# Order of work in the projection stage of a two-layer block: the first sums in the order of need, longer lags for the keys' norm, the first query weights split by the vector engine

## What was changed

The turn of the keys' norm moves in each engine's program: sum by DVE from stage 1 to 2, power by POOL from 2 to 4, scaling by DVE from 4 to 6, transposes by PE from 7 to 9, copy and store from 8 to 10; the square stays at 0, and the turns now reach into n = 4. In n = 0 the two last context sums and the low parts 5 and 6 of the context go behind later steps, and so does qk_w; ACT's high parts 5 and 6 go from s = 1 to s = 3. The low parts of the first four query weights are all made by DVE, where POOL made two. In n = 9 the query sums, the transposes, the evacuation, the scores and the mask move by one slot.

```diff
--- before.py
+++ after.py
@@ -71,7 +71,7 @@
     nc, x_in, mask0, mask1, ctx_t, l0_q, l0_k, l0_v, l0_o, q_norm, k_norm, f0_a, f0_b, f0_r, f0_keys,
     bias, ln_w, l1_q, l1_k, l1_v, l1_o, f1_p1, f1_s1, f1_p3, f1_s3, f1_p2, f1_s2, shift_l, shift_r, out,
 ):
-    q0_c = Chunks(None, "PDPD")
+    q0_c = Chunks(None, "DDDD")
     l0_c = Chunks(q0_c, "PPDDDPPP", GROUPS - 1)
     l0e_c = Chunks(l0_c, "PDDD")
 
@@ -409,7 +409,7 @@
         def k0_turn(n, slot, stage):
 
             t = 28 * (n - 1) + slot - stage
-            return t // 5 if 1 <= n <= 3 and t >= 0 and t % 5 == 0 and t // 5 < 16 else None
+            return t // 5 if 1 <= n <= 4 and t >= 0 and t % 5 == 0 and t // 5 < 16 else None
 
         def su_row(n, m_, t, u):
 
@@ -579,9 +579,9 @@
                                 su_store(n, summed(n, 5, u) - 1, 1, 1, u)
                             if s == 6:
                                 su_store(n, summed(n, 6, u), 1, 0, u)
-                    if 1 <= n <= 3:
+                    if 1 <= n <= 4:
                         for u in range(UNITS):
-                            i = k0_turn(n, 4 * s + u, 8)
+                            i = k0_turn(n, 4 * s + u, 10)
                             if i is not None:
                                 m_, b = k0_tile(i)
                                 sp.wait_ge(kt_out, i + 1)
@@ -676,9 +676,9 @@
             pool.wait_ge(op_low, RING)
             for n in range(SUS):
                 for s in range(STEPS):
-                    if 1 <= n <= 3:
+                    if 1 <= n <= 4:
                         for u in range(UNITS):
-                            i = k0_turn(n, 4 * s + u, 2)
+                            i = k0_turn(n, 4 * s + u, 4)
                             if i is not None:
                                 pool.wait_ge(k_eps, i + 1)
                                 if i >= 1:
@@ -689,10 +689,6 @@
                     g = STEPS * n + s + RING
                     if g < STEPS * SUS:
                         operand_low(pool, g)
-                    if n == SUS - 1 and s == 3:
-                        for c in range(4):
-                            if q0_c.pattern[c] == "P":
-                                low(pool, q0_c, 0, c, wq_slot(0, 1, c), wq_slot(0, 0, c))
 
             def square(s, b):
                 pool.wait_ge(q_out, s + 1)
@@ -823,7 +819,7 @@
                     if i in (0, 4):
                         act.wait_ge(su_dve, summed(0, 1, 3) if i == 0 else SUMS)
                     act.activation(k_sq[:, i % 2, :], k_raw[:, i, :], ACT.Square).then_inc(k_squared, 1)
-                i = k0_turn(n, slot, 8)
+                i = k0_turn(n, slot, 10)
                 if i is not None:
                     act.wait_ge(kt_mm, i + 1)
                     if i == 0:
@@ -847,7 +843,7 @@
                         for k in (2, 3, 4):
                             context_high(k)
                             operand_high(k)
-                    if n == 0 and s == 1:
+                    if n == 0 and s == 3:
                         context_high(5)
                         context_high(6)
 
@@ -1227,7 +1223,7 @@
             operand_low(dve, 2)
 
             def hook(n, slot):
-                i = k0_turn(n, slot, 1)
+                i = k0_turn(n, slot, 2)
                 if i is not None:
                     dve.wait_ge(k_squared, i + 1)
                     if i >= 1:
@@ -1237,7 +1233,7 @@
                     if i >= 1:
                         dve.wait_ge(k_rstd, i)
                     dve.tensor_scalar(sc0[:, 1, :], sc0[:, 0, :], EPS * P, None, ALU.add).then_inc(k_eps, 1)
-                i = k0_turn(n, slot, 4)
+                i = k0_turn(n, slot, 6)
                 if i is not None:
                     dve.wait_ge(k_rstd, i + 1)
                     k_own = heads4(k_raw[:, i, :])
@@ -1255,13 +1251,14 @@
                     if slot == 15:
                         for c in range(4):
                             lows(q0_c, 0, c, lambda q: wq_slot(0, q, c))
-                    if slot == 21:
+                    if slot == 20:
                         dve.wait_ge(op_low, STEPS * SUS)
                         q_sums(0)
                     if slot == 23:
+                        q_sums(1)
+                    if slot == 24:
                         qt_evac(0)
-                        q_sums(1)
-                    if slot == 25:
+                    if slot == 26:
                         masked(0)
 
             for n in range(SUS):
@@ -1278,11 +1275,14 @@
                         context_low(3)
                         weight_sum(0, 3)
                     if n == 0 and s == 2:
+                        context_low(4)
+                    if n == 0 and s == 3:
                         context_sum((), 2, x[:, 4:6, :], x[:, 6:8, :], x[:, 4:6, :], ALU.subtract)
                         context_sum((1,), 2, stg[:, 4:6, :], x[:, 2:4, :], stg[:, 2:4, :], ALU.subtract)
-                        context_low(4)
+                    if n == 0 and s == 4:
                         context_low(5)
                         context_low(6)
+                    if n == 0 and s == 6:
                         dve.wait_ge(small_loaded, 16 * 7)
                         dve.scalar_tensor_tensor(qk_w[:, :], qn_w[:, :], float(P) ** 0.5, kn_w[:, :], ALU.mult, ALU.mult).then_inc(qk_w_set, 1)
                     if n + 1 < SUS and s == 6:
@@ -1659,7 +1659,7 @@
                     for u in range(UNITS):
                         unit(n, s, u)
                         slot = 4 * s + u
-                        i = k0_turn(n, slot, 7)
+                        i = k0_turn(n, slot, 9)
                         if i is not None:
                             pe.wait_ge(k_hat, i + 1)
                             if i >= 2:
@@ -1676,9 +1676,9 @@
                                 q_mms(0, 0, 0, lambda kt: wait_lows(pe, q0_c, 0, kt, kt))
                             if slot == 20:
                                 q_mms(1, 1, 0, None)
-                            if slot == 22:
+                            if slot == 23:
                                 q_transposes(0, 0)
-                            if slot == 24:
+                            if slot == 25:
                                 scores0(0, 0, 0)
 
             def pt(s):
```

## The program it belongs to

```python
def _rmsnorm(x, w):
    var = jnp.mean(x * x, axis=-1, keepdims=True)
    return x * jax.lax.rsqrt(var + EPS) * w

def _L0_xattn_ref(hidden, context, mask, Wq, Wk, Wv, Wo, q_norm_w, k_norm_w):   # H 32, KVH 8, HD 128
    q = heads(hidden @ Wq.T)                     # 8 batches x 128 tokens x 512 -> 32 heads of 128
    k = heads(context @ Wk.T)                    # 8 heads of 128, each shared by 4 query heads
    v = heads(context @ Wv.T)
    q = _rmsnorm(q, q_norm_w)
    k = _rmsnorm(repeat(k, 4), k_norm_w)
    probs = softmax(q @ k.T / sqrt(128) + mask)
    return (probs @ repeat(v, 4)) @ Wo.T

x = x + _L0_xattn_ref(_layernorm(x), ctx, ...)
x = x + _L0_ffn_ref(_layernorm(x), ...)          # 64 experts of rank 8, top 16
x = x + _L1_xattn_ref(_layernorm(x), ctx, ...)   # 32 heads, own key and value per head, position bias
x = x + _L1_ffn_ref(_layernorm(x), ...)          # 4-bit weights, silu gate
```

## The kernel as it stood

| | before |
|---|---|
| median of 3 runs | 1750.05 us |
| profiled execution, its own time | 1749.37 us |
| its span in the trace | 1747.2 us |
| PE busy | 1680.1 us, 96% of the span |
| DVE busy | 1254.3 us, 72% |
| ACT busy | 729.4 us, 42% |
| POOL busy | 579.8 us, 33% |
| mean granted clock of TensorE | 0.985 |
| the chain that ended last, by engine | PE 85%, DVE 9%, issue 3% |
| PE busy in the first 40 us | 26.1 us |
| PE busy from 40 to 60 us, granted clock | 18.4 us, 0.87 |
| PE busy from 160 to 180 us, granted clock | 20.0 us, 0.88 |

### Profiler output for the unedited kernel

One profiled execution on the slowest core, in us unless ns is written; L12 is line 12 of the kernel. 1 busy time (PEld: TensorE's weight loads), 2 busy tenths in 40 slices (PEclk: granted clock), 3 DMA queues, 4 the chain that ended last, 5 costly groups with the idle time before them and its releaser, 6 DMA issues.

```text
span 1747.2 us, 26898 instructions
## 1 busy us (share of the span) xinstructions
PE 1680.1 (96%) x8496; PEld 1405.5 (80%) x8496; DVE 1254.3 (72%) x2256; ACT 729.4 (42%) x1867; POOL 579.8 (33%) x436
## 2 busy tenths in 40 slices
PE   6999999998999999999998878999999999989998
PEld 5777888887788888888887767888888888868887
DVE  8787766765877777787888566666666666777775
ACT  4233322242544444454544336545445454542221
POOL 2454444434544545545543211111111111122221
PEclk9999999999999999999999989999999999989999
DMA  4364555543311111111101102322333323313231
GB/s 148 119 184 158 180 196 181 166 145 103 109 61 33 53 60 42 42 60 43 47 24 66 53 1 90 114 99 90 110 113 113 106 88 106 130 57 98 100 108 49
DMA packets 120679, 167.87 MB, mean 96 GB/s; under 512 B 9248, under 2 KB 62752, under 8 KB 120608
## 3 DMA queue, kind: packets, MB, share of 16 engines
q1 hardware_dynamic: 119712, 166.76, 29.5%
q10 hardware_dynamic: 896, 0.21, 0.1%
HBM read 122.89 MB, written 44.04 MB: 96 GB/s over the span
## 4 chain that ended last, share of the span: by engine, by line
PE 85%; DVE 9%; issue 3%; POOL 1%; ACT 1%; DMA 1%; SPq 0%; DVEq 0%; ACTq 0%; POOLq 0%
PE bank L298 24%; PE bank L300 23%; PE bank L299 23%; PE bank L326 5%; PE bank L1863 3%; PE bank L1654 3%; PE bank L1820 3%; DVE w_o L290 1%; DVE raw L1155 1%; DVE k_raw L1244 1%; POOL wop L402 1%; DMA raw<-l_k_dram 1%; DVE cb L1126 0%; DVE q_t L1197 0%; DVE x L1294 0%
## 5 line engine op out<-in xcount | busy, mean ns | idle before, releaser
L402 POOL TENSOR_TENSOR wop<-raw,wop 128x1024 fp32r<-128x1024 f32 x67 | 161.5, 2416 | 213.6 <-ACT wop L789 213.6
L298 PE MATMUL bank<-w_o,o_t 128*128 128x512 f32 x512 | 212.6, 415 | 1.4 <-DVE x L1294 1.4
L300 PE MATMUL bank<-w_o,o_t 128*128 128x512 f32 x512 | 201.3, 393 | 0.0
L299 PE MATMUL bank<-w_o,o_t 128*128 128x512 f32 x512 | 199.8, 390 | 0.0
L290 POOL TENSOR_TENSOR w_q<-raw,w_q 128x512 fp32r<-128x512 f32 x32 | 42.2, 1319 | 401.0 <-ACT w_q L286 401.0
L298 PE MATMUL bank<-wop,cb 128*128 128x512 f32 x336 | 134.8, 401 | 15.4 <-DVE p1t L1165 7.9
L789 ACT ACTIVATE wop<-raw 128x1024 fp32r<-128x1024 f32 x69 | 72.0, 1058 | 167.7 <-PE bank L300 162.1
L1521 DVE TENSOR_TENSOR x<-bank,x 128x512 f32<-128x512 f32 x128 | 88.1, 691 | 65.5 <-PE bank L300 64.5
L299 PE MATMUL bank<-wop,cb 128*128 128x512 f32 x336 | 132.9, 396 | 0.0
L300 PE MATMUL bank<-wop,cb 128*128 128x512 f32 x336 | 132.8, 395 | 0.0
L701 POOL TENSOR_TENSOR q_sq<-q_raw 128x512 f32<-128x512 f32 x64 | 71.2, 1113 | 164.1 <-ACT q_raw L802 164.1
(11 more groups left out here) (202 smaller groups left out, 4435.0 us busy)
## 6 DMA issues: line engine op xcount, KB each, us to landing
v_d<-stg SPq DMA_DIRECT2D x80, 256.0 KB, 2.6
k_d<-stg SPq DMA_DIRECT2D x64, 256.0 KB, 2.2
raw<-l_q_dram SPq DMA_DIRECT2D x64, 256.0 KB, 3.0
raw<-l_o_dram SPq DMA_DIRECT2D x64, 256.0 KB, 3.8
k_t<-k_d SPq DMA_DIRECT2D x32, 512.0 KB, 5.0
v<-v_d SPq DMA_DIRECT2D x32, 512.0 KB, 3.3
raw<-l_v_dram SPq DMA_DIRECT2D x20, 512.0 KB, 4.0
raw<-l_k_dram SPq DMA_DIRECT2D x19, 512.0 KB, 4.4
```

The costliest lines, as they stand in the source:

```text
L298: pe.matmul(dst, lh, rh, start=(first and k == 0), stop=False)
L299: pe.matmul(dst, lh, rl, start=False, stop=False)
L300: last = pe.matmul(dst, ll, rh, start=False, stop=(final and k == n - 1))
L402: eng.tensor_tensor(wop[:, g % RING, 1], raw_block(W_OPERAND[g % STEPS]), wop[:, g % RING, 0].bitcast(F32), ALU.subtract).then_inc(op_low, 1)
```

## Expected

The prediction took TensorE to bound the stage; gains of 6 to 6.5, 2.5 and 4.3 us, of which 1 may return, sum to 12 to 13 us, giving 1738.0 us, range 1733 to 1744.

## Timing with the edit

Run time went down by 0.63%.

The kernel after takes 1739.96 us, the median of 5 runs (1738.51 to 1741.52); the kernel before, measured in the same rounds, 1750.82 us (1748.59 to 1752.67). The ratio is 0.9937, 95% interval 0.9922 to 0.9951: about 11 us, or 0.6%, faster.

What follows compares the result with a forecast made beforehand.

Steps and rivals of the forecast that it cites:

- The first product: Steps 3 to 6 of n = 0: TensorE's 7.9 us wait and slow matmuls behind it go; net gain 6 to 6.5 us.
- the new wait: Ahead of step 5 of n = 0, behind context_low(5): TensorE waits a new 2 to 3.3 us.
- The keys' norm: Three waits of 8.1 us move to tiles 0, 5 and 11, leaving 5.6 us; gain 2.5 us.
- The last product: The 1.3 us wait for GpSimd's low part and the 3.0 us wait for q_raw go; gain 4.3 us.
- new waits for q_t: In the last product, 1 us of the 4.3 us gain may return as waits for q_t.
- nearly all of it would reach the end: Of the 12 to 13 us sum, nearly all is on the path, as TensorE has work behind every wait.

## Looking back

### Why the prediction was right, and where it was not

The forecast was 1738.0 us, in a range of 1733 to 1744; the kernel takes 1739.96. The main cause of the gain is that TensorE, which bounds this stage, no longer stands behind work of VectorE and GpSimd that nobody needed yet. Three waits of 7.9, 3.0 and 1.3 us are gone, and a new one of 3.2 us has come. Between marks that both traces share, the first product became 5.1 us shorter, the last 5.1 us, the products with the keys' norm 0.3 us, and the spans differ by 10.4 us. The forecast's terms were 6 to 6.5, 2.5 and 4.3 us, the last with up to 1 us given back: 11.8 to 13.3 in sum. That the last product gave 0.8 us more than its term made up for a part of the 3.1 to 3.6 us missing in the others, and this was luck.

(The products are counted from n = 0, each in steps of four slots; the keys' norm has 16 tiles, from tile 0 on, one in five slots.)

- The first product: right in mechanism. TensorE stood 7.9 us because VectorE did two context sums, three low parts and qk_w ahead of the first bank of step 3. With the order of this product alone put back, the 7.9 us wait came back and the next product started 4.7 us later (60.25 us against 55.51). The forecast also named the new wait, for the low part that now stands between the last bank of step 4 and step 5, as 2 to 3.3 us; it is 3.2. With that one low part ahead of the banks of step 4 the wait went, and the kernel took 1735.2 us.
- The size of this term was 6 to 6.5 us and came out at 5.1. (From the forecast's own numbers, 7.9 and 1.5 us gained and 2 to 3.3 lost, it is 6.1 to 7.4.) Missing was the lower clock behind the new wait: seven matmuls started 0.43 us apart, not 0.23, which is 7 x 0.20 = 1.4 us. The forecast had counted such a stretch where a wait goes (about 1.5 us behind the 7.9 us one, where the trace has 9 slow matmuls, 1.8 us) and in its sum not where one comes.
- The keys' norm is the step that failed. The forecast said 5.6 us of waits would be left of 8.1, a gain of 2.5 us. 7.7 us were left (2.2, 4.1 and 1.5), and the slow matmuls behind the longest of them moved with it, from 11 in n = 3 to 11 in n = 2. With the lags alone put back the three waits were 2.5, 1.7 and 3.9 us again, and the products from n = 1 to n = 4 took 2.0 us longer, of which 1.6 us are slow matmuls behind a wait that in the kernel before had none behind it. The reason given was right: power and transposes had moved together, five slots apart as before, so that longer lags only choose which tile meets the weight sums at a product's start. The two waits for tiles 0 and 5 were each set 0.8 us too short; the forecast gives no working for them, so that it stays open what in it was too small. For the third the wrong tile was named: it is tile 10, whose scaling now falls to slot 0 of n = 3 and stands behind 5.2 us of weight sums on VectorE, and not tile 11.
- That the distance counts, not the lag, was shown by moving sum and power back alone, with scaling and transposes left late: seven slots between power and transposes instead of five. Only the 1.8 us wait of tile 10 and three of 0.2 us were left, the stretch with the norm was 8.0 us shorter, and the kernel took 1732.0 us.
- The last product was right and a little better than said: 5.1 us, not 4.3 with up to 1 given back. The forecast feared new waits for q_t; the first of them fell from 0.62 to 0.20 us instead. The waits account for 4.8 of the 5.1 us, and 0.3 stays open. With the slots alone put back the 3.0 us wait for q_raw returned and the stretch was 3.9 us longer; with two low parts back on GpSimd the 1.3 us wait returned and it was 1.5 us longer. VectorE did have the time for two low parts more: its four took 4.7 us, and no wait of TensorE for a bank came of it.
- That nearly all of it would reach the end was right. From the third scores on, both executions need 1298.6 us. That the two agree so well is in part chance: of the six other traces one needs 1298.4 us from there on, and the five in which a stretch of slow matmuls follows a wait near 934 us need 1300.0 to 1301.2 us.

### What to carry to other kernels

On an in-order engine that feeds the bounding one, put each piece of work right ahead of its first use, and look what then stands between the bounding engine's last product and its next: here one low part of 1.2 us in the wrong place cost 3.2 us of wait and, in the profiled execution, 1.4 us of clock. In a chain of short steps over several engines, make longer the one distance in which a producer can be held up; moving all stages alike only changes which item is late. A difference of 1 to 2 us in 1740 is better read between marks in two traces than from medians, once the slow matmuls between the marks are counted.

### What the runs showed of the hardware that had not been expected

**Stretches of slow matmuls come and go between executions.** The same wait is followed by the lower clock in one trace and not in another, though the instructions around it are the same; each kernel was traced once, so the traces compared are of different kernels. The 3.2 us wait at 39 us, in five traces: seven slow matmuls in the kernel after, none with the keys' turns put back, seven, eight and 13 in the others. The 2.2 us wait for tile 0, in five traces: none in three, the kernel after among them, six with the last slots put back, eight with the first product put back. A short wait near 934 us, far behind the change: no slow matmul before, after and with the first product put back, eight in each of the five others (there between 929 and 944 us). One of these is the kernel with the keys' turns put back, whose timeline of PE is:
```profile
42.00 0.47 PE L298 MATMUL bank<-wop,cb 128*128 128x512 f32 x1 [3.22 <-issue]
...
934.32 0.47 PE L298 MATMUL bank<-p_t,v_st 128*128 128x512 f32 x1 [1.84 <-issue]
...
935.18 0.75 PE L298 MATMUL bank<-w_o,o_t 128*128 128x512 f32 x1
935.73 0.63 PE L299 MATMUL bank<-w_o,o_t 128*128 128x512 f32 x1
...
937.86 0.63 PE L298 MATMUL bank<-w_o,o_t 128*128 128x512 f32 x1
```
From 934 to 938 us its granted clock is 0.62. The kernel after, with 1.00, has this in the same place:
```profile
934.13 0.47 PE L298 MATMUL bank<-p_t,v_st 128*128 128x512 f32 x1 [1.85 <-issue]
934.98 0.47 PE L298 MATMUL bank<-w_o,o_t 128*128 128x512 f32 x1
```
Each such stretch is worth 1 to 2.6 us (5 to 13 matmuls, 0.20 us each). Runs of one and the same kernel differ in the same way: the slower mostly have the lower mean granted clock (0.986 at 1738.5 us and 0.984 at 1741.5 for the kernel after). The four undone parts, by medians, add up to 1.4 + 6.2 + 6.5 + 2.0 = 16.1 us, more than the 10.9 measured; between marks, with the slow matmuls of the norm's stretch taken off, they add up to 4.7 + 0.4 + 3.9 + 1.5 = 10.5. The Trainium skill, TensorE: Matmul & The Clock Gate, section "What's actually happening", says that the gate's view of activity runs free of the kernel, so that the place of a transition varies from run to run. The stretches that come and go fit this, but no run here shows the cause.

**GpSimd stretches VectorE's work, even the smallest.** Beside a low part on GpSimd, VectorE's 128 x 1024 low part took 2.47 and 3.39 us (1.23 alone), the scaling of a tile 2.82 (0.68 alone), and qk_w with one element per partition 2.29 (0.15 alone). Where an instruction stands relative to GpSimd's work thus changed its price two to fifteen times. The traces also show where the time goes: the stretched instruction ends shortly behind GpSimd's, by no more than its own undisturbed time. In the kernel after, GpSimd's low part ends at 41.03 us and VectorE's of 1.23 us at 42.10; the next two end at 44.34 and 45.42; qk_w ended at 40.82 us before, 0.02 us behind GpSimd. An instruction that takes one of its operands from a bank was not stretched (0.69 us at 39.02, with GpSimd at work). The Trainium skill, GPSIMD Engine Reference, section "1. Specifications", has the SBUF interfaces shared with VectorE, with contention for its instructions with two SBUF inputs or in a 2-port mode; the three kinds above have two SBUF inputs, and the runs agree, with these numbers.
